# Attention over edges: every gather waits for the gather two ahead of it, on a semaphore of its own

## The chip, the cores and the metric

The kernel runs on one core of a Trainium2 chip. The metric is the time of one execution on the device, in microseconds (us); the time of before is the median of three runs. A profile of one more execution, with its trace, tells what every engine did and when.

## The reference, cut to what matters

The whole program is a graph layer with attention, a dense layer with experts, two more graph layers and a second layer with experts, on 3125 nodes of 256 values. The change touches the attention alone, which runs over 53125 edges (the inputs `src` and `dst`, sorted by `dst`):

```python
Q = (h @ Wq).reshape(n, H, HD)          # H = 8 heads of HD = 32
K = (h @ Wk).reshape(n, H, HD)
V = (h @ Wv).reshape(n, H, HD)
score = jnp.einsum('ehd,ehd->eh', K[src], Q[dst]) / np.sqrt(HD) + edge_bias
m = jax.ops.segment_max(score, dst, num_segments=n)
ex = jnp.exp(score - m[dst])
denom = jax.ops.segment_sum(ex, dst, num_segments=n)
attn = ex / denom[dst]
out = jax.ops.segment_sum(attn[:, :, None] * V[src], dst, num_segments=n)
return out.reshape(n, DIM) @ Wp + bp
```

Every edge needs the row K and V of its source node, and these rows lie in HBM in no order.

## The kernel before

The stages of the program follow one another, each in a block of its own; at the end of a block all engines meet. The stage of this change is the function `attention_edges`. Ahead of it, K and V of all nodes have been written to an HBM table `kv` with 520 float32 values in a row (2080 bytes). The edges are cut into tiles of 128, two tiles make a pair (`GT = 2`), and the pairs are worked through in order in turns of eight (`GTURN = 8`); in this input there are 28 turns, so 224 pairs `u`.

For each pair, five engines each run a loop of their own and meet through semaphores:

- GpSimd (POOL) waits until the row numbers of the pair are there (`idx_ready`), and then issues two gathers (line L949), one for each tile `j`. A gather is an indirect DMA: 128 rows of `kv`, 266 KB, into `kv_pair`. The buffer is one of a ring of eight (`r`). Each gather adds 16 to the semaphore of its ring place, `kv_in[r]`, when its data has landed. A semaphore `tally` is counted up after every wait.
- VectorE (DVE) waits for both gathers of the pair, multiplies K with Q (`qk_prod`, L980), weighs V of the pair before (L959), copies the row numbers of the pair seven ahead (`gather_idx`, L966), adds the products up by head (L986) and adds finished sums into the accumulator (L972).
- ScalarE (ACT) makes the one-hot matrices and the exponentials, TensorE (PE) turns the one-hot matrices (L1050), spreads Q to the edges (L1058) and adds weighed rows up by destination node (L1066).

GpSimd's row numbers are copied seven pairs ahead of the pair that VectorE works on, so up to seven pairs of gathers can be issued ahead of use. Nothing in GpSimd's loop waits for a landing.

Of the kernel before, what the change touches and what calls it, by code (L numbers as in the profile page):

```python
# [38 lines left out]
GT = 2  # L39
GTURN = 8  # L40
# [147 lines left out]
def wait_if(eng, sem, value):  # L188

    if not isinstance(value, int) or value > 0:  # L190
        eng.wait_ge(sem, value)
# [25 lines left out]
def back_of(n, turn):  # L217
# [1 line left out]
    return 16 * TOPK * turn * (1 if n >= TOGETHER else GN)  # L219


SOFTWARE = (["amax_kv_in"] + [f"kv_in{r}" for r in range(GTURN)] +
            [f"scattered{layer}_{g}" for layer, count in ((0, NGRP), (1, UNITS)) for g in range(count)] +
            [f"y_in{n}" for n in range(NT) if n == own_or_first(n)])

# [1 line left out]
def at(i, n=1):  # L227
    return bass.ds(i, n)
# [655 lines left out]
def group_of(nc, engine, table, u):  # L884


    packed, = table_values(nc, engine, table, u, [GPACK * (NT + 1) - 1])
    why = "the chip computed the table within these bounds"
    return (nc.s_assert_within(packed & (GPACK - 1), 0, ET, skip_runtime_bounds_check_because=why),
            nc.s_assert_within(packed >> (GPACK.bit_length() - 1), 0, NT, skip_runtime_bounds_check_because=why))  # L890


def attention_edges(k):
# [9 lines left out]
    RING = GTURN  # L903
    SOON = RING - 1
    with ExitStack() as s:
        def sb(name, shape, dt=F32):
            return s.enter_context(nc.sbuf_tensor(name, shape, dt))

        def sem(name):
            return s.enter_context(nc.semaphore(name))  # L910

        kv = [sb(f"kv_pair{r}", [P, GT, KVW]) for r in range(RING)]
        idx = [sb(f"gather_idx{r}", [P, GT], I32) for r in range(RING)]
# [8 lines left out]
        pQ = [s.enter_context(nc.psum_tensor(f"p_edge_q{q}", [P, GT, 4 * P], F32)) for q in range(2)]  # L922
        pT = [s.enter_context(nc.psum_tensor(f"p_turned{q}", [P, 4, P], F32)) for q in range(2)]
        pA = [s.enter_context(nc.psum_tensor(f"p_sums{q}", [P, 4 * P], F32)) for q in range(2)]
        kv_in, idx_ready = [k[f"kv_in{r}"] for r in range(RING)], sem("idx_ready")
        tally = sem("tally")
        oh_ready, turned, oht_ready, q_ready = sem("oh_ready"), sem("oh_turned"), sem("oht_ready"), sem("q_ready")
        prod_ready, red_ready, exp_ready, wv_ready = (sem("prod_ready"), sem("red_ready"), sem("exp_ready"),
# [4 lines left out]
        def over_pairs_of_tiles(eng, step):  # L933

            turns = eng.value_load(k["GTURNS"][0:1, 0:1], min_val=2, max_val=NG // GTURN - 1)
            for r in range(RING):
                step(r, r, 0, True)
            with eng.Fori(1, turns) as i:
                for r in range(RING):
                    step(RING * i + r, r, i, False)  # L940
            return turns

        @block.gpsimd
        def _(pool):
            def step(u, r, i, first):
                pool.wait_ge(idx_ready, u + 1)
                pool.sem_inc(tally, 1)
                for j in range(GT):
                    pool.indirect_dma_start(kv[r][:, j, :], None, a["kv"], bass.IndirectOffsetOnAxis(  # L949
                        ap=idx[r][:, j:j + 1], axis=0)).then_inc(kv_in[r], 16)  # L950

            over_pairs_of_tiles(pool, step)

        @block.vector
        def _(dve):
            def weigh(u, r):
                dve.wait_ge(exp_ready, u + 1)

                dve.tensor_tensor(wv[r % 4][:, :, 0:D].rearrange("p j (h c) -> p j h c", c=HD),  # L959
                                  kv[r][:, :, QW:KVW].rearrange("p j (h c) -> p j h c", c=HD),  # L960
                                  wv[r % 4][:, :, D:VW].unsqueeze(3).to_broadcast([P, GT, HEADS, HD]),
                                  ALU.mult).then_inc(wv_ready, 1)

            def fetch(u, r):
                t, _ = group_of(nc, ENG.DVE, k["GROUPS"], u)
                dve.tensor_copy(idx[r][:], k["SRC"][:, at(t, GT)]).then_inc(idx_ready, 1)  # L966

            def accumulate(u, q, sums, before):
                _, w = group_of(nc, ENG.DVE, k["GROUPS"], u)
                dve.wait_ge(sums_ready, sums)  # L970
                dve.wait_ge(acc_done, before)
                dve.tensor_tensor(ACC[:, at(w), :], ACC[:, at(w), :], pA[q][:, 0:VWC].unsqueeze(1),  # L972
                                  ALU.add).then_inc(acc_done, 1)

            def step(u, r, i, first):
                q = r % 2
                dve.wait_ge(kv_in[r], 16 * GT * (i + 1))
                dve.wait_ge(q_ready, u + 1)
                wait_if(dve, red_ready, u)
                dve.tensor_tensor(prod[:], kv[r][:, :, 0:QW], pQ[q][:, :, 0:QW], ALU.mult).then_inc(prod_ready, 1)  # L980
                if not (first and r == 0):
                    weigh(u - 1, (r - 1) % RING)
                fetch(u + SOON, (r + SOON) % RING)
                dve.wait_ge(prod_ready, u + 1)
                wait_if(dve, exp_ready, u - 1)
                dve.tensor_reduce(red[q][:].rearrange("p j h -> p (j h)"),  # L986
                                  prod[:].rearrange("p j (h c) -> p (j h) c", c=HD + 1), AX.X,
                                  ALU.add).then_inc(red_ready, 1)
                if not (first and r < 3):
                    accumulate(u - 3, 1 - q, u, u + 1)  # L990

            for v in range(4):
                dve.memset(wv[v][:, :, VW:VWC], 1.0)
            dve.sem_inc(acc_done, 4)
            for u in range(SOON):
                fetch(u, u)
            n = over_pairs_of_tiles(dve, step)
            weigh(RING * n - 1, RING - 1)
            accumulate(RING * n - 3, 1, RING * n, RING * n + 1)
            accumulate(RING * n - 2, 0, RING * n + 1, RING * n + 2)  # L1000
            accumulate(RING * n - 1, 1, RING * n + 2, RING * n + 3)
# [2490 lines left out]
def program(nc, a):  # L3492


    with ExitStack() as life:
# [4 lines left out]

        for name in SOFTWARE:
            k[name] = life.enter_context(nc.semaphore(name))
# [8 lines left out]
        with ExitStack() as gnn:  # L3511
# [4 lines left out]
            with ExitStack() as att:  # L3516
                keep("CF", [P, F_END], F32, att)
                keep("DST", [P, ETP], F32, att)
                keep("SRC", [P, ETP], I32, att)
                keep("BIAS", [P, ETP], F32, att)  # L3520
                keep("FLAG", [P, 1], F32, att)
                keep("MAXRUNS", [1, 2], I32, att)
                keep("GROUPS", [1, NG], I32, att)
                keep("GTURNS", [1, 1], I32, att)
                keep("WTAB", [1, 2 * (NW + 2)], I32, att)
                keep("MOST", [P, 4], F32, att)
                keep("QX", [P, NT + 1, QW], F32, att)
                keep("COUNT", [P, QS], F16, att)
                keep("COUNTF", [P, QS], F32, att)
                keep("NOUGHT", [P, P], F16, att)  # L3530
                keep("SMOD", [P, ETP + CHUNK], F32, att)
                keep("KEY", [P, ETP + CHUNK], F32, att)
                front(k)
                keep("ACC", [P, NT + 1, VWC], F32, att)
                keep("WHERE", [P, NT + 1, P], F32, att)
                adjacency(k)
                attention_max(k)
                attention_edges(k)
                attention_out(k)
# [22 lines left out]
```

## Time and profile before

| | us |
|---|---|
| median of 3 runs (2409.54 to 2411.12) | 2411.05 |
| profiled execution | 2409.27 |
| its span, from first to last instruction | 2407.4 |
| from the first gather of the stage to its last | 428.4 to 996.1 |
| VectorE's part of the stage ends at about | 1008 |

Times in the trace count from the start of the span. An engine's busy time is the time in which it works; an idle stretch is put down to what ended it ("releaser"), and "issue" means that it waited for nothing that the profile shows. For a DMA, the view gives the time from the start of the issuing instruction to the landing, which is the last step of its semaphore.

### The profile page before, as it was taken

The numbers are of one execution on the slowest core, as the hardware profiler recorded it, in microseconds if no ns is written. First come the engines' busy times: TensorE is split into PE (matmuls) and PEld (weight loads), VectorE is DVE, ScalarE is ACT, GpSimd is POOL, SyncE is SP. The second block draws the span as 40 slices with busy tenths as digits, with TensorE's granted clock in tenths as the row PEclk, the third lists the DMA queues.
The fourth block names the chain that finished last, engine by engine and source line by source line (L and its number), as shares of the span: only waits on it lengthen the run. The fifth ranks groups of instructions, "written<-read, shape, count | busy, mean of one in ns | idle before, by whom it ended". The sixth has DMA issues, their size and how long they took to land. (4 is left out here: it accounts for less than half of the span.)

```text
span 2407.4 us, 46762 instructions
## 1 busy us (share of the span) xinstructions
PE 2043.6 (85%) x10923; PEld 1625.0 (67%) x10924; DVE 1430.6 (59%) x3232; ACT 1225.2 (51%) x2528; POOL 868.4 (36%) x865
## 2 busy tenths in 40 slices
PE   7678887788888888869985495599999979999995
PEld 4334444566666666558875384499999968888885
DVE  8679997799999999873445533357434454111111
ACT  3469997677777777522323242254465523322221
POOL 4400000677777777420000767351031213031232
PEclk9889999899999999989995698699999989999998
DMA  4542111677777777410000675334334454665664
GB/s 165 234 187 76 74 74 72 179 209 211 209 210 210 209 210 210 133 46 0 0 0 1 231 216 153 104 104 121 115 101 116 122 188 172 219 211 192 216 229 152
DMA packets 152023, 354.09 MB, mean 147 GB/s; under 512 B 23298, under 2 KB 106695, under 8 KB 147335
## 3 DMA queue, kind: packets, MB, share of 16 engines
q1 hardware_dynamic: 95896, 197.12, 24.4%
q0 software_dynamic: 45520, 145.80, 21.2%
q10 hardware_dynamic: 10528, 10.23, 1.3%
q8 instruction: 37, 0.61, 0.1%
q14 instruction: 42, 0.34, 0.0%
HBM read 275.05 MB, written 78.00 MB: 147 GB/s over the span
## 5 line engine op out<-in xcount | busy, mean ns | idle before, releaser
L949 POOL DMA_INDIRECT kv_pair<-kv,gather_idx x448 | 432.5, 965 | 147.7 <-issue 114.2
L3267 PE MATMUL ge_p<-ge_y_high,ge_counts_wide 128*128 128x256 f32 (+1 forms) x1250 | 323.2, 297 | 3.7 <-ACT ge_counts_wide L2562 1.7
L1058 PE MATMUL p_edge_q<-QX_kept,onehot_turned 128*128 x904 | 261.7, 412 | 66.2 <-ACT onehot_turned L1021 65.8
L3267 PE MATMUL ge_p<-ge_y_low,ge_counts_wide 128*128 128x256 f32 (+1 forms) x1250 | 307.9, 285 | 0.0
L1058 PEld LDWEIGHTS p_edge_q<-QX_kept,onehot_turned 128*128 128x128 f32 x904 | 153.9, 190 | 171.1 <-issue 156.3
L3267 PEld LDWEIGHTS ge_p<-ge_y_high,ge_counts_wide 128*128 128x128 f32 x1250 | 241.9, 194 | 7.7 <-DVE R_kept L2765 2.4
L830 PE MATMUL adj_p<-adj_onehot_src,adj_onehot_key 128*128 128x416 f16 x1200 | 235.9, 348 | 10.3 <-DVE adj_onehot_src L781 5.3
L3267 PEld LDWEIGHTS ge_p<-ge_y_low,ge_counts_wide 128*128 128x128 f32 x1250 | 242.5, 194 | 1.2
L1066 PE MATMUL p_sums<-R_kept 128*128 128x265 f32 x896 | 237.6, 388 | 0.0
L3388 PE MATMUL ge_p<-ge_y,ge_pack 128*128 128x256 f32 x928 | 209.8, 385 | 9.9 <-ACT ge_column_sums L2660 6.2
L2562 ACT CAST ge_counts_wide<-ge_counts 128x1664 fp32r<-128x1664 uint16 (+1 forms) x100 | 152.6, 1527 | 126.3 <-PE ge_p L3267 126.3
L3388 PEld LDWEIGHTS ge_p<-ge_y,ge_pack 128*128 128x128 f32 x928 | 178.9, 193 | 36.3 <-ACT ge_column_sums L2660 7.0
L1010 ACT ACTIVATE dst_distance<-WHERE_kept,DST_kept 128x128 f32 x456 | 158.3, 394 | 67.0 <-issue 66.9
L781 DVE TENSOR_SCALAR adj_onehot_src<-COUNT_kept,SMOD_kept 128x832 f16<-128x832 f16 x500 | 190.6, 448 | 0.0
L3065 DVE TENSOR_SCALAR ge_y<-ge_p,ge_rows 128x256 f32<-128x256 f32 x60 | 29.8, 539 | 255.0 <-DMA ge_rows<-experts 229.3
L830 PEld LDWEIGHTS adj_p<-adj_onehot_src,adj_onehot_key 128*128 128x128 f16 x1200 | 110.7, 99 | 101.2 <-issue 6.8
L980 DVE TENSOR_TENSOR qk_prod<-kv_pair,p_edge_q 128x528 f32<-128x528 f32 x224 | 156.3, 698 | 13.7 <-issue 6.2
L1066 PEld LDWEIGHTS p_sums<-R_kept 128*128 128x128 f32 x896 | 153.4, 191 | 15.1 <-DVE ACC_kept L972 0.3
L986 DVE TENSOR_REDUCE qk_sum<-qk_prod 128x16 f32<-128x528 f32 x224 | 155.4, 694 | 0.2 <-issue 0.2
L959 DVE TENSOR_TENSOR R_kept<-kv_pair,R_kept 128x512 f32<-128x512 f32 x224 | 153.3, 684 | 0.0
L2114 POOL DMA_INDIRECT slots_in<-R_kept,SLOT x50 | 54.3, 1085 | 257.3 <-DVE R_kept L2180 243.0
L2660 ACT ACTIVATE ge_hidden<-ge_p,ge_pack 128x256 f32<-128x256 f32 x120 | 56.6, 473 | 157.4 <-PE ge_p L3388 157.4
(576 smaller groups left out, 3854.8 us busy)
## 6 DMA issues: line engine op xcount, KB each, us to landing
ge_pack<-experts SPq DMA_DIRECT2D x29, 2052.0 KB, 8.8
ge_counts<-adj SPq DMA_DIRECT2D x400, 104.0 KB, 2.3
adj<-adj_counts SPq DMA_DIRECT2D x100, 208.0 KB, 1.9
experts_rows<-slots_in SPq DMA_DIRECT2D x30, 256.0 KB
ge_column_sums<-slots_in SPq DMA_DIRECT2D x30, 256.0 KB, 6.4
slots_out<-experts_y ACTq DMA_DIRECT2D x29, 256.0 KB, 2.8
kv_pair<-kv,gather_idx POOLq DMA_INDIRECT x448, 3.7
slots_in<-R_kept SPq DMA_DIRECT2D x2, 3328.0 KB, 13.2
```

Of the source, the lines that this page charges most:

```text
L781: ins = dve.tensor_scalar(ohs[p][:, c, :], count[:], column(smod, t + c), None, ALU.is_equal)
L830: mm = pe.matmul(pA[p][:, c, 0:QS // 2], ohk[p][:, n, :], ohs[p][:, n, c * (QS // 2):(c + 1) * (QS // 2)], start=False, stop=False)
L949: pool.indirect_dma_start(kv[r][:, j, :], None, a["kv"], bass.IndirectOffsetOnAxis(ap=idx[r][:, j:j + 1], axis=0)).then_inc(kv_in[r], 16)
L959: dve.tensor_tensor(wv[r % 4][:, :, 0:D].rearrange("p j (h c) -> p j h c", c=HD), kv[r][:, :, QW:KVW].rearrange("p j (h c) -> p j h c", c=HD),
L980: dve.tensor_tensor(prod[:], kv[r][:, :, 0:QW], pQ[q][:, :, 0:QW], ALU.mult).then_inc(prod_ready, 1)
L986: dve.tensor_reduce(red[q][:].rearrange("p j h -> p (j h)"), prod[:].rearrange("p j (h c) -> p (j h) c", c=HD + 1), AX.X, ALU.add).then_in ...
L1010: ins = act.activation(dist[q][:, j, :], where[:, at(w), :].squeeze(1), ACT.Square, scale=-1.0, bias=column(k["DST"], t + j))
L1058: mm = pe.matmul(pQ[q][:, j, 0:QW], oht[q][:, j, :], QX[:, at(w), :].squeeze(1), start=True, stop=True)
L1066: mm = pe.matmul(pA[q][:, 0:VWC], oh[r][:, j, :], wv[r % 4][:, j, :], start=(j == 0), stop=(j == GT - 1))
L2562: act.copy(wide[g % 2][:, 0:cols], raw[g % RING].rearrange("p q s -> p (q s)")[:, 0:cols]).then_inc(wide_ready, 1)
L3267: mm = pe.matmul(bank[:, off:off + D], wide[parity][:, j * P:(j + 1) * P], part[:, at(m), :].squeeze(1), start=opening and off == 0 and pa ...
L3388: mm = pe.matmul(pH[c][:, 0:BT], pack[b][:, lo:lo + P], tT[b][:, d, :], start=(d == 0), stop=(d == KD - 1))
```

## The change

Each of the two gathers of a pair gets a semaphore of its own (`kv_in[r][j]` in place of `kv_in[r]`). Ahead of gather `j` of a pair, GpSimd now waits until gather `j` of the pair before has landed: that is the gather two ahead of it in order. VectorE waits for two semaphores where it waited for one. The number of gathers, their order, their sizes and their buffers are as before.

```diff
-SOFTWARE = (["amax_kv_in"] + [f"kv_in{r}" for r in range(GTURN)] +
+SOFTWARE = (["amax_kv_in"] + [f"kv_in{r}_{j}" for r in range(GTURN) for j in range(GT)] +
...
-        kv_in, idx_ready = [k[f"kv_in{r}"] for r in range(RING)], sem("idx_ready")
+        kv_in = [[k[f"kv_in{r}_{j}"] for j in range(GT)] for r in range(RING)]
+        idx_ready = sem("idx_ready")
...
                 pool.wait_ge(idx_ready, u + 1)
-                pool.sem_inc(tally, 1)
                 for j in range(GT):
+                    if r > 0:
+                        pool.wait_ge(kv_in[r - 1][j], 16 * (i + 1))
+                    elif not first:
+                        pool.wait_ge(kv_in[RING - 1][j], 16 * i)
+                    pool.sem_inc(tally, 1)
                     pool.indirect_dma_start(kv[r][:, j, :], None, a["kv"], bass.IndirectOffsetOnAxis(
-                        ap=idx[r][:, j:j + 1], axis=0)).then_inc(kv_in[r], 16)
+                        ap=idx[r][:, j:j + 1], axis=0)).then_inc(kv_in[r][j], 16)
...
-                dve.wait_ge(kv_in[r], 16 * GT * (i + 1))
+                for j in range(GT):
+                    dve.wait_ge(kv_in[r][j], 16 * (i + 1))
```

GpSimd's instructions in the loop over turns, before, from the first pair of a turn on (`kv_pair0` is the buffer of ring place 0, `idx_ready` the semaphore of the row numbers):

```order
L949 DMA kv_pair0<-kv,gather_idx0 128x520 [waits idx_ready]
L949 DMA kv_pair0<-kv,gather_idx0 128x520
L946 REGISTER_ALU
L949 DMA kv_pair1<-kv,gather_idx1 128x520 [waits idx_ready]
L949 DMA kv_pair1<-kv,gather_idx1 128x520
```

The same place after the change:

```order
L952 REGISTER_ALU [waits idx_ready]
L954 DMA kv_pair0<-kv,gather_idx0 128x520 [waits kv_in7_0]
L954 DMA kv_pair0<-kv,gather_idx0 128x520 [waits kv_in7_1]
L947 REGISTER_ALU
L950 ISA [waits idx_ready]
L954 DMA kv_pair1<-kv,gather_idx1 128x520 [waits kv_in0_0]
L954 DMA kv_pair1<-kv,gather_idx1 128x520 [waits kv_in0_1]
L947 REGISTER_ALU
L954 DMA kv_pair2<-kv,gather_idx2 128x520 [waits idx_ready,kv_in1_0]
L954 DMA kv_pair2<-kv,gather_idx2 128x520 [waits kv_in1_1]
```

No gather has moved in the order; each has now a wait for the landing of the gather that stands two rows of gathers above it. The wait is carried by the counting of `tally` just ahead of the gather.

## Rows read from the trace of the kernel before

**Rows 1.** The page: busy time, share of the span and instructions of each engine.

```profile
PE 2043.6 (85%) x10923; PEld 1625.0 (67%) x10924; DVE 1430.6 (59%) x3232; ACT 1225.2 (51%) x2528; POOL 868.4 (36%) x865
```

**Rows 2.** Windows: stretch, its length, busy time by engine, TensorE clock, DMA share, GB/s.

```profile
93.00:147.00 54.00, 25.21 (x116) 11.73 (x117) 32.10 (x52) 20.50 (x23) 12.23 (x3) 0.72 0.87 365
414.00:434.00 20.00, 7.76 (x22) 4.59 (x23) 7.19 (x24) 6.33 (x16) 5.91 (x7) 0.50 0.21 53
434.00:1008.00 574.00, 507.21 (x2244) 361.99 (x2243) 519.31 (x1120) 440.62 (x1345) 428.10 (x444) 1.00 0.75 207
```

**Rows 3.** Waits from 440 to 995 us: total us, times, longest.

```profile
POOL kv_pair L949 <- issue: 112.4, 369, 0.3
POOL kv_pair L949 <- DVE gather_idx L966: 21.0, 69, 0.3
DVE qk_prod L980 <- DMA kv_pair<-kv,gather_idx: 1.7, 3, 1.2
```

**Rows 4.** Timeline of GpSimd: first gather and the last two (start, duration).

```profile
428.36 0.95 POOL L949 DMA_INDIRECT kv_pair<-kv,gather_idx  x1 [11.53 <-DVE gather_idx L966]
...
994.86 0.95 POOL L949 DMA_INDIRECT kv_pair<-kv,gather_idx  x1 [0.31 <-issue]
996.11 0.95 POOL L949 DMA_INDIRECT kv_pair<-kv,gather_idx  x1 [0.30 <-issue]
```

**Rows 5.** Tile view of kv_pair: landing of all 448 gathers.

```profile
DMA to landing us min/median/max: 3.4/3.7/5.6
```

**Rows 6.** The same view, the first gather alone, then the second alone.

```profile
DMA to landing us min/median/max: 3.4/3.4/3.4
...
DMA to landing us min/median/max: 3.5/3.5/3.5
```

**Rows 7.** Timeline of all engines at the start of the stage.

```profile
427.38 0.17 DVE L966 COPY gather_idx<-SRC_kept 128x2 int32 x1 [0.54 <-issue]
...
432.12 0.94 POOL L949 DMA_INDIRECT kv_pair<-kv,gather_idx  x1 [0.30 <-issue]
...
435.83 0.71 DVE L980 TENSOR_TENSOR qk_prod<-kv_pair,p_edge_q 128x528 f32<-128x528 f32 x1 [1.04 <-DMA kv_pair<-kv,gather_idx]
```

**Rows 8.** Chain that ended last, at its end: start, us, what.

```profile
2383.62 2.15 DMA slots_out<-ge_z
...
2385.97 0.76 issue
2386.73 0.98 POOL ge_back L2717
```

**Rows 9.** Timeline where a scatter of GpSimd starts after VectorE.

```profile
1323.52 2.83 DVE L2180 TENSOR_SCALAR R_kept<-X_kept,RSTD_kept,NMR_kept 128x256 f32<-128x256 f32 x8 [0.54 <-PEq L1710]
...
1324.26 1.03 POOL L2114 DMA_INDIRECT slots_in<-R_kept,SLOT  x1 [242.36 <-DVE R_kept L2180]
```

**Rows 10.** Source views: landing of 50 gathers of L2132, of 50 of L2717.

```profile
DMA to landing us min/median/max: 2.7/3.2/4.6
...
DMA to landing us min/median/max: 2.7/2.9/7.9
```

**Rows 11.** Timeline of TensorE: the stage's matmuls near its start, and in its middle.

```profile
430.61 0.69 PE L1050 MATMUL p_turned<-C_kept,R_kept 128*128 128x128 f32 x2 [0.62 <-ACT R_kept L1015]
431.12 2.12 PE L1058 MATMUL p_edge_q<-QX_kept,onehot_turned 128*128 x4
...
599.94 1.15 PE L1058 MATMUL p_edge_q<-QX_kept,onehot_turned 128*128 x4 [0.51 <-ACT onehot_turned L1021]
600.93 0.38 PE L1050 MATMUL p_turned<-C_kept,R_kept 128*128 128x128 f32 x2
601.15 1.06 PE L1066 MATMUL p_sums<-R_kept 128*128 128x265 f32 x4
```

**Rows 12.** Timeline at the end of the stage.

```profile
1000.87 0.70 DVE L980 TENSOR_TENSOR qk_prod<-kv_pair,p_edge_q 128x528 f32<-128x528 f32 x1
...
1008.49 0.22 POOL L1263 COPY EDGES_IN_kept<-ACC_kept 128x25 f32<-128x25 f32 x1 [11.43 <-POOLq L905]
```

## The prediction

> **What bounds the kernel now.** I read the page first, for the shares of the engines. GpSimd is busy for only 36% of the span [rows 1], so on the page it looks far from being a limit. But a share of the whole span says nothing on one stage, so the second view is that of windows. In the stage of the change, from 434 to 1008 us, the four compute engines are busy for 441 to 507 us (TensorE 507.2, VectorE 519.3, ScalarE 440.6) and GpSimd for 428 us of 574; the DMA engines are busy for 0.75 of the time and TensorE's clock is at its full level, 1.00 [rows 2].
>
> Third, the waits of the stage. GpSimd's gathers wait 112.4 us in 369 pieces for nothing that the profile shows, none longer than 0.3 us, and 21.0 us for row numbers, again never over 0.3 us [rows 3]. So 0.3 us is just the distance that stands between two gathers in any case, and with 0.95 us for the instruction itself a gather takes 1.25 us of GpSimd, as the last two show (994.86 to 996.11) [rows 4]. A pair cannot be faster than 2.50 us. The pairs do take this: the first gather of pair 0 starts at 428.36 and that of pair 223 at 994.86, so 566.5 us for 223 steps, 2.54 us each [rows 4]. The stage runs at the pace at which GpSimd can issue gathers, and TensorE and VectorE (507.2 and 519.3 us for 224 pairs, 2.26 and 2.32 us each) run just inside it.
>
> Fourth, the landing. From the start of a gather to its landing the median is 3.7 us [rows 5]. That is longer than a pair takes, so at any time about three gathers (3.7 / 1.27) are under way. It costs nothing now, because the gathers are issued well ahead of use: VectorE waits for a landing 1.7 us in the whole stretch [rows 3]. This is the latency that the change lays open.
>
> **The change, part by part.**
>
> *The wait in GpSimd.* Gather j of a pair may start only when gather j of the pair before has landed. So there are two chains, one of the gathers j = 0 and one of the gathers j = 1, and in each of them a step is: start of a gather, its landing, GpSimd sees the semaphore, start of the next. The two chains lie beside each other, since a gather needs GpSimd for 1.25 us only. The time of a pair becomes landing + restart, and 223 such steps follow one another.
>
> *Landing.* With two gathers under way the queues are emptier than now. The nearest rows are the first two gathers of the stage, which start into idle DMA queues: 3.4 and 3.5 us [rows 6]. With the queues full it is 3.7 [rows 5]. The second chain always has one gather ahead of it, like the second gather, so I take 3.45. The bounds: below, the median of 3.2 us of the gathers of the expert layer, which move rows of 256 values where these have 520 [rows 10]; above, the loaded 3.7. VectorE's view agrees with the whole length: it starts on the second pair at 435.83, 3.71 us after its second gather started at 432.12 [rows 7].
>
> *Restart.* No gather of the trace waits on a landing of another one, but the chain at the end of the program shows the same thing after a store: the store is issued at 2383.62 and has landed 2.15 us later, at 2385.77; the last queue instruction that waits is over at 2385.97; then 0.76 us pass until the gather starts at 2386.73 [rows 8]. The 0.20 us between landing and that end hold three queue instructions. Here one stands in between (the count of `tally`), for which I take 0.04 us. So 0.80 us. The start of the stage says the same: the first row numbers are ready at 427.38 + 0.17 = 427.55, the first gather starts at 428.36, 0.81 us later [rows 4, 7]. Between gathers that follow without a wait it is 0.30, because GpSimd's sequencer works ahead; a wait on a landing takes this away. One row has less: the first of eight VectorE operations (2.83 us, so 0.35 each) ends at about 1323.87 and a scatter starts at 1324.26, 0.39 us [rows 9]. There the wait sits on the DMA itself, with no counting in front; here it is on the count, so I take 0.80 and keep 0.39 for a rival.
>
> *Sum of the stage.* 3.45 + 0.80 = 4.25 us for a pair; 223 × 4.25 = 947.8 us where it is 566.5 now: +381.3.
>
> *What is queued behind the wait.* On GpSimd only the further gathers; there is no other work in this block. VectorE waits for them, and through it ScalarE and TensorE. VectorE's own work, 2.32 us a pair, lies under the 4.25 us. Row numbers cannot come late: they are copied seven pairs ahead of the pair that VectorE is on.
>
> *The second wait of VectorE, the registers, the eight more semaphores.* One more queue instruction a pair on VectorE and two more on GpSimd, under 0.1 us each as the pieces between 2385.77 and 2385.97 are [rows 8]. VectorE has 1.9 us of slack in each new pair, and GpSimd's arithmetic is done while it waits. Zero; if the cover were gone, 224 × 0.1 = 22 us.
>
> *The end of the stage.* Now the last gather starts at 996.11 and lands some 3.7 us later, at 999.8, but VectorE starts on the last pair at 1000.87 because it runs behind [rows 4, 12]. Afterwards VectorE is never behind: −1.1 us. The rest, up to 1008.49, stays.
>
> *Total.* The profiled execution took 2409.27 us, 1.9 more than its span. 2409.27 + 381.3 − 1.1 = 2789.5; the median of the runs shown is 1.8 above the profiled one: 2791.
>
> The Trainium skill has a rule that speaks against the change: "DMA: Bandwidth & Descriptors", section "Rules for kernel authors", advises to issue a DMA early and wait on its semaphore late, so that the fixed cost overlaps. By that rule the time goes up, as the rows say. The same page, section "Anatomy of one DMA", gives a fit of about 2.0 us plus bytes over 436 GB/s, an estimate of 2.6 us for 266 KB; the rows have 3.4 for the same thing, so the measured 3.4 to 3.5 stands in the sum. By the page's fit a pair would take 3.4 us and the whole some 2603 us.
>
> **The rivals.**
>
> *Landing stays at the loaded 3.7.* For it: the median of 448 gathers. Against: the first two. A pair takes 4.5 us: 223 × 4.5 − 566.5 = +437, 2847 in all. Unequal landings of the two chains, which GpSimd issues in order, can add some 0.05 a pair, 11 us.
>
> *Quick restart, 0.39 us.* For it: rows 9. A pair takes 3.84 us, +289.8, 2700 in all.
>
> *Short landing, 2.7 us*, the shortest of the smaller gathers [rows 10]. A pair takes 3.5 us, +214, 2624 in all. Against it stands that no gather of this table landed under 3.4.
>
> *TensorE becomes the bound.* TensorE's work of 2.26 us in 4.25 us leaves it busy for 0.53 of the time. In a stretch where it was busy for 25.2 of 54 us the granted clock was 0.72 on average, and in the 20 us at the start of the stage, with 7.8 us of work, it was at its lower level, 0.50 (1.2 GHz) [rows 2]. There two turns of the one-hot take 0.69 us and the four matmuls of Q 2.12, against 0.38 and 1.15 at the full 2.4 GHz; the sums, 1.06 at full level, would take about 1.95 by the same ratio [rows 11]. That is 4.76 us a pair, over 4.25: +495, 2905 in all, were the clock low throughout. Against it: at that pace TensorE is busy all the time, and with 0.88 busy in today's stage the clock was granted in full. So I expect a clock that goes to and fro, up to seven pairs of backlog that takes up the slow stretches, and little of this in the time. "TensorE: Matmul & The Clock Gate", section "What's actually happening", in the Trainium skill says as much: the clock is held low by default and activity releases it.
>
> *Not slower.* One mechanism: gathers that have fewer others beside them land so much sooner that the wait is over before GpSimd is free. The point from which it decides is a landing of 2.54 − 0.80 = 1.74 us. 0.95 us of this is GpSimd's own instruction, and the shortest landing of any gather shown is 2.7. Or the wait never binds, by its counts: but 16 × (i + 1) on place r − 1, and 16 × i on place 7, is just the pair before. The time would then be 2411. Something that makes it faster than that has at most VectorE's 1.7 us to gain, which is under 0.2% (4.8 us), about what a measurement can tell from no change.
>
> **How the numbers follow.** Forecast as summed, with landings from 3.2 to 3.6 us: 0.74. Loaded landing: 0.10. Low clock: 0.05. Quick restart: 0.04. Short landing: 0.04. Not slower: 0.03, of it 0.02 the same and 0.01 faster. Slower by over 0.2%: 0.97. The low end of the range is the forecast with a landing of 3.2 (4.0 us a pair, +325.5, 2735); the high end the loaded landing with its 11 us on top, 2860. Both hold 0.84.
>
> **What would show it.** Gathers of one pair to the next 4.25 us apart; landing 3.4 to 3.5; GpSimd's gathers idle some 2.3 us a pair (about 520 us in all), ended by the landing of kv_pair; qk_prod waiting for kv_pair for about 1.9 us a pair, 400 us in all, where it waited 1.7; the stage's transfer rate from 207 down to about 125 GB/s; the clock in the stage under 1.00. All other stages are as long as before. I am wrong if restart is not 0.80, if landing falls well under 3.4, or if VectorE waits for TensorE in place of the gathers.

## The result, and the profile after

The changed kernel takes 2804.59 us (median of 8 runs, 2801.68 to 2806.09) against 2410.73 for the kernel before: a ratio of 1.1625, with a 95% interval of 1.1607 to 1.1644. It is slower by some 394 us; forecast were 2791 us and a range of 2735 to 2860.

The windows of the stage, after (columns as in [rows 2]):

```profile
434.00:1404.00 970.00, 622.56 (x2247) 431.77 (x2246) 522.76 (x1122) 446.67 (x1348) 449.32 (x447) 0.86 0.46 123
```

The stage lasts 970 us where it lasted 574 [rows 2]. VectorE and ScalarE have about as much work in it as before (522.8 and 446.7 us where 519.3 and 440.6 stood); GpSimd is busy for 449.3 where it was 428.1, though it issues the same gathers. The transfers run at 123 GB/s in place of 207, and TensorE's granted clock is 0.86 on the mean.

The waits from 440 to 1390 us, after (who, for what, total us, times, longest):

```profile
DVE qk_prod L986 <- DMA kv_pair<-kv,gather_idx: 437.2, 220, 4.3
POOL kv_pair L954 <- DMA kv_pair<-kv,gather_idx: 373.7, 216, 2.7
```

GpSimd now waits for landings, which it never did [rows 3], and VectorE's 1.7 us of waiting for a landing [rows 3] have become 437.2. The first gather and the last two, from GpSimd's timeline after:

```profile
429.20 0.95 POOL L954 DMA_INDIRECT kv_pair<-kv,gather_idx  x1 [11.56 <-DVE gather_idx L971]
...
1388.79 0.94 POOL L954 DMA_INDIRECT kv_pair<-kv,gather_idx  x1 [0.56 <-issue]
1391.90 1.43 POOL L954 DMA_INDIRECT kv_pair<-kv,gather_idx  x1 [2.17 <-DMA kv_pair<-kv,gather_idx]
```

From 429.20 to 1388.79 there are 223 steps of 4.30 us, where 223 steps of 2.54 stood [rows 4]. 223 × 4.30 − 566.5 = +393 us: the whole loss lies in this stage, and the rest of the program is as long as it was. From the stage's end at 1402.87 to the end of the span at 2802.8 it is 1399.9 us; before it was 1398.9 [rows 12].

The gathers of the stage, after (first as a group of the lines view: busy us, mean ns of one, idle us before them and what ended it; then the landings of the tile view):

```profile
L954 POOL DMA_INDIRECT kv_pair<-kv,gather_idx x448 | 451.7, 1008 | 524.0 <-DMA kv_pair<-kv,gather_idx 375.9 <-issue 135.6 <-DVE gather_idx L971 12.5
...
DMA to landing us min/median/max: 3.2/3.4/4.4
```

The landing has fallen from 3.7 [rows 5] to 3.4, and GpSimd sits idle for 524.0 us before gathers, close to the 520 that were forecast. The 135.6 us of it that stand under "issue" are waits for a landing too, nearly all: in 215 of these 228 waits the landing came while GpSimd was still in the gather before. But a gather now holds GpSimd for 1008 ns on the mean where it was 965, and that was in no term of the sum. The experiments from e5 on are about this.

### The profile page after: what moved, and what is told of

Its sections match the earlier page's. It is cut to its first block and busy times, and to the rows that moved or that the text cites. A ratio compares the mean times of both kernels' runs of the same rounds, so it can differ in the third digit from the quotient of the medians.

```text
span 2802.8 us, 47263 instructions
## 1 busy us (share of the span) xinstructions
PE 2158.2 (77%) x10923; PEld 1694.2 (60%) x10924; DVE 1433.0 (51%) x3232; ACT 1230.5 (44%) x2528; POOL 887.8 (32%) x865
## 5 line engine op out<-in xcount | busy, mean ns | idle before, releaser
L954 POOL DMA_INDIRECT kv_pair<-kv,gather_idx x448 | 451.7, 1008 | 524.0 <-DMA kv_pair<-kv,gather_idx 375.9
L1064 PE MATMUL p_edge_q<-QX_kept,onehot_turned 128*128 x904 | 306.2, 469 | 345.0 <-DVE qk_prod L986 344.2
L1064 PEld LDWEIGHTS p_edge_q<-QX_kept,onehot_turned 128*128 128x128 f32 x904 | 175.6, 216 | 474.1 <-issue 453.2
L1036 ACT ACTIVATE R_kept<-qk_sum,BIAS_kept 128x8 f32<-128x8 f32 x448 | 110.4, 293 | 435.6 <-DVE qk_sum L992 435.6
L1072 PE MATMUL p_sums<-R_kept 128*128 128x265 f32 x896 | 297.1, 464 | 0.3 <-DVE R_kept L964 0.3
L1072 PEld LDWEIGHTS p_sums<-R_kept 128*128 128x128 f32 x896 | 190.6, 236 | 26.5 <-issue 0.7
```

Of the source, the lines that this page charges most:

```text
L1064: mm = pe.matmul(pQ[q][:, j, 0:QW], oht[q][:, j, :], QX[:, at(w), :].squeeze(1), start=True, stop=True)
L1072: mm = pe.matmul(pA[q][:, 0:VWC], oh[r][:, j, :], wv[r % 4][:, j, :], start=(j == 0), stop=(j == GT - 1))
```

## The experiments

The theory: in this stage one pair takes the longer of GpSimd's own 2.50 us and of (landing + restart) × 2 / d, where d is how far back the gather lies for which a gather waits. The rivals: the waits or the new semaphores themselves cost something at any distance; or it is the low clock of TensorE; or more gathers in flight would bring nothing.

**e1_sems_only: the two semaphores without the wait.** Against the changed kernel:

```diff
                 pool.wait_ge(idx_ready, u + 1)
+                pool.sem_inc(tally, 1)
                 for j in range(GT):
-                    if r > 0:
-                        pool.wait_ge(kv_in[r - 1][j], 16 * (i + 1))
-                    elif not first:
-                        pool.wait_ge(kv_in[RING - 1][j], 16 * i)
-                    pool.sem_inc(tally, 1)
```

> One semaphore for each gather and two waits on VectorE, but no wait for a landing on GpSimd. Theory (the cost is landing plus restart, laid open by GpSimd's wait): as before the change, 2411 us within 0.2%, 2.54 us a pair. Rival (the second semaphore and VectorE's second wait cost something): 224 pairs times some 0.1 us, 2433 us.

Measured: 2413.89 us, ratio to before 1.0006 (0.9993 to 1.0018). The semaphores and VectorE's second wait cost nothing that can be measured; the wait on GpSimd is the whole loss.

**e2_ahead4, e3_ahead3, e4_ahead1: another distance.** The wait looks back d gathers in place of two (here 3):

```diff
-                    if r > 0:
-                        pool.wait_ge(kv_in[r - 1][j], 16 * (i + 1))
+                    back, slot = divmod(GT * r + j - 3, GT)
+                    if back >= 0:
+                        pool.wait_ge(kv_in[back][slot], 16 * (i + 1))
                     elif not first:
-                        pool.wait_ge(kv_in[RING - 1][j], 16 * i)
+                        pool.wait_ge(kv_in[RING + back][slot], 16 * i)
```

> GpSimd waits for the gather four ahead in place of two. Theory: four gathers share one landing and restart of 4.3 us, 2.15 us a pair, which is less than the 2.54 us that GpSimd needs anyway: 2411 us within 0.3%. Rival (any wait in front of a gather takes GpSimd's lead away, 0.78 us of restart in place of 0.30 each time): 448 times 0.48 us more, 2626 us.

> GpSimd waits for the gather three ahead. Theory: a landing and restart of 4.3 us for every three gathers, 2.87 us a pair, 223 times 0.33 us more than before: 2484 us. Rival (any wait takes the lead away, whatever the distance): 2626 us, the same as with four. Rival (few gathers in flight bring little, the step is set by something else): 2411 us.

> GpSimd waits for the gather just before: one in flight at a time. Theory: 3.4 us of landing and 0.78 us of restart for every gather, 8.36 us a pair, 5.82 more than before, 223 times: 3709 us, the transfer rate of the stage some 64 GB/s. Rival (a gather that is alone lands much sooner, at 2.7 us): 6.96 us a pair, 3397 us.

The tile view of kv_pair for d = 1, then 3, then 4 (instruction time in ns; first and last start; landing):

```profile
L955 POOL DMA_INDIRECT kv_pair<-kv,gather_idx x448: 944/944/1441, 428.1 to 2310.4; - x150
DMA to landing us min/median/max: 3.2/3.4/4.2
```

```profile
L955 POOL DMA_INDIRECT kv_pair<-kv,gather_idx x448: 940/944/1440, 428.9 to 1093.7; - x150
DMA to landing us min/median/max: 3.3/3.6/4.6
```

```profile
L955 POOL DMA_INDIRECT kv_pair<-kv,gather_idx x448: 940/946/1346, 428.9 to 1012.2; - x150
DMA to landing us min/median/max: 3.3/3.7/5.0
```

A step is (last start − first start) / 447; times d it is what one gather takes from its start to the start of the one that waited for it:

| d | time, us (ratio to before) | step, us | step × d | median landing |
|---|---|---|---|---|
| 1 | 3722.48 (1.5426, 1.5401 to 1.5452) | 4.21 | 4.21 | 3.4 |
| 2, the change | 2804.59 (1.1625, 1.1607 to 1.1644) | 2.154 | 4.31 | 3.4 |
| 3 | 2507.63 (1.0396, 1.0378 to 1.0413) | 1.487 | 4.46 | 3.6 |
| 4 | 2425.22 (1.005, 1.0035 to 1.0065) | 1.305 | 5.22 | 3.7 |
| no wait, e1 | 2413.89 | 1.271 | | 3.7 |

The first three are one law, landing plus some 0.8 us, divided by d; at 4 GpSimd's own 1.25 us takes over. A rival with a price for each wait would have made all four alike. The misses are instructive. With d = 3 I had carried over 4.30, but the landing rises with the number under way (3.6), and 24 us were missing. With d = 4 I expected nothing and it is 0.5%, 15 us of stage against e1 (583.3 against 568.3). GpSimd's group of lines splits them, e2 first, then e1:

```profile
L955 POOL DMA_INDIRECT kv_pair<-kv,gather_idx x448 | 440.6, 983 | 155.5 <-DMA kv_pair<-kv,gather_idx 100.5 <-issue 34.4 <-DVE gather_idx L972 20.7
```

```profile
L950 POOL DMA_INDIRECT kv_pair<-kv,gather_idx x448 | 433.1, 967 | 147.7 <-issue 111.8 <-DVE gather_idx L967 35.9
```

7.8 us are idle time, 7.5 are gathers that take longer in GpSimd. The loaded landing of 3.7 with 0.8 of restart leaves only 0.5 us to the 5.0 us that four gathers take, and landings reach up to 5.0.

**e5_copy_late and e6_copy_act: what makes gathers long.** In the changed kernel 59 of the 448 gathers take 1.43 us of GpSimd, all the others 0.94, and each of the 59 had VectorE's copy of row numbers in it, starting 0.52 us after its own start. (Some 160 of the short ones had it in them as well, 0.70 us after their start.) e5 moves the call of `fetch`, which makes the copy, behind the reduction; e6 gives the copy to ScalarE. Both take out the first line, and e6 adds the others:

```diff
-                fetch(u + SOON, (r + SOON) % RING)
...
+                ahead, _ = group_of(nc, ENG.Activation, k["GROUPS"], u + SOON)
+                act.copy(idx[(r + SOON) % RING][:], k["SRC"][:, at(ahead, GT)]).then_inc(idx_ready, 1)
```

> The changed kernel, with VectorE's copy of the row numbers moved from ahead of its reduction (qk_sum) to behind it, some 0.7 us later. In the changed kernel 59 of 448 gathers take 1.43 us of GpSimd in place of 0.94 and land at 3.86 us in place of 3.41, each with that copy starting 0.52 us into them. Theory (the copy holds GpSimd up): it falls outside the gathers, the 59 go to nearly none, 2804 minus 59 times 0.45 over 2, 2791 us. Rival (the long gathers come from the turn of the loop or from somewhere else): 59 remain, 2804 us.

> The changed kernel, with the copy of the row numbers made by ScalarE in place of VectorE. Theory (only VectorE's copy holds GpSimd up): no gather over 1.2 us, landing 3.41 on the mean, 2791 us. Rival (any engine's write of row numbers, or the loop's turn, does it): long gathers remain, 2804 us.

Measured: e5 2805.89 us, still 59 long gathers; e6 2783.05 us, 7 long ones. The theory of the copy fell with e5: the copy had gone to 1.14 us after the start and nothing changed. e6 does not show the copy as the cause either, since it shifts VectorE's other operations against the gathers too; but it showed the price: 52 gathers fewer, 0.48 us each, is 25.1 us, and the stretch from the first gather to the last shrinks from 962.7 to 937.9 us, by 24.8. My price of half was wrong, since all 59 are second gathers of a pair, on one chain, and add up.

**e7_filler: TensorE's clock.** Eight more transposes a pair on TensorE, whose result nobody reads:

```diff
                 pe.wait_ge(acc_done, u + 3)
+                for _ in range(FILL):
+                    pe.transpose(pA[q][:, 3 * P:4 * P], ident, ident)
```

> The changed kernel, with eight more transposes of a constant a pair on TensorE, about 1.5 us of work whose result nobody reads, so that its clock is granted in full. Theory (the low clock is hidden under the landings): clock 0.98 to 1.00 in the stage in place of 0.86, time the same, 2804 us within 10. Rival (the low clock lengthens pairs, 4.30 us on the mean where the quickest take 4.1): 223 times 0.2 us less, 2760 us.

Measured: 2807.79 us. The window of the stage:

```profile
434.00:1390.00 956.00, 701.12 (x3977) 555.29 (x3977) 515.51 (x1108) 442.43 (x1334) 448.24 (x445) 0.99 0.46 124
```

The clock is at 0.99 in place of 0.86 and the time is the same: the low clock lay under the landings.

**e8_sems_copy_act: a version that was to beat both.** e1 with the copy on ScalarE as in e6.

> A semaphore for each gather, no wait for a landing on GpSimd, and the copy of the row numbers on ScalarE: a version that may beat both. Theory (GpSimd sets the pace at 1.25 us a gather, and what is over 2.50 us a pair comes from VectorE's copy and late row numbers): 2.50 us a pair, 223 times 0.04 less than before, 2402 us. Rival (ScalarE, with 0.25 us more a pair, becomes late for TensorE and VectorE): 2411 to 2440 us.

Measured: 2451.24 us, ratio 1.0164 (1.015 to 1.0177). That is slower than the theory said, and above the rival's range too; and the rival's reason, that TensorE and VectorE would set the pace, does not hold. A group of lines and a piece of the timeline:

```profile
L950 POOL DMA_INDIRECT kv_pair<-kv,gather_idx x448 | 468.9, 1047 | 147.8 <-issue 134.7 <-DVE gather_idx L967 12.2 <-ACT gather_idx L1030 0.9
```

```profile
701.44 0.69 DVE L960 TENSOR_TENSOR R_kept<-kv_pair,R_kept 128x512 f32<-128x512 f32 x1
701.75 1.20 POOL L950 DMA_INDIRECT kv_pair<-kv,gather_idx  x1 [0.30 <-issue]
703.25 0.95 POOL L950 DMA_INDIRECT kv_pair<-kv,gather_idx  x1 [0.30 <-issue]
```

GpSimd still runs without a break, at 2 × (1.047 + 0.305) = 2.70 us a pair: its gathers have become longer, with VectorE's copy gone. The gather that starts 0.31 us after VectorE's weighing of V takes 1.20 us; the next one, which meets none, 0.95. I went through all gathers of the ten traces that stood by then, those of before and after included. A gather that starts x us after the weighing does, x between 0.04 and 0.55, takes about 0.95 + (0.55 − x); one that starts up to 0.15 ahead of it, or later than 0.55, takes 0.95. In the changed kernel (timeline of VectorE and GpSimd):

```profile
905.43 0.94 POOL L954 DMA_INDIRECT kv_pair<-kv,gather_idx  x1 [1.63 <-DMA kv_pair<-kv,gather_idx]
905.53 0.69 DVE L964 TENSOR_TENSOR R_kept<-kv_pair,R_kept 128x512 f32<-128x512 f32 x1
...
909.43 0.69 DVE L964 TENSOR_TENSOR R_kept<-kv_pair,R_kept 128x512 f32<-128x512 f32 x1
909.51 1.43 POOL L954 DMA_INDIRECT kv_pair<-kv,gather_idx  x1 [1.61 <-DMA kv_pair<-kv,gather_idx]
```

0.10 us ahead of the weighing a gather is short; 0.08 after it, 1.43 us.

The trace of the changed kernel also shows why only second gathers are held. The landing of a pair's second gather releases both GpSimd's next second gather, which starts 0.78 us after it, and VectorE's product, which the weighing follows. In the held cases the product starts 0.08 us after the landing and the weighing 0.70, just ahead of the gather; in nearly all others they start about 0.25 and 0.88 us after it, and the gather comes first. Why VectorE starts now sooner and now later stays open.

**e9_weigh_late and e10_sems_weigh_late: the weighing elsewhere.** On VectorE the reduction goes first, then the weighing and the copy; e9 in the changed kernel, e10 in e1:

```diff
-                if not (first and r == 0):
-                    weigh(u - 1, (r - 1) % RING)
-                fetch(u + SOON, (r + SOON) % RING)
                 dve.wait_ge(prod_ready, u + 1)
                 wait_if(dve, exp_ready, u - 1)
                 dve.tensor_reduce(red[q][:].rearrange("p j h -> p (j h)"),
...
+                if not (first and r == 0):
+                    weigh(u - 1, (r - 1) % RING)
+                fetch(u + SOON, (r + SOON) % RING)
```

> The changed kernel, with VectorE's weighing of V (R_kept from kv_pair, two inputs from SBUF) and the copy moved behind the reduction. In the runs so far a gather that starts 0.05 to 0.5 us after the start of that weighing takes 0.95 us plus what is left up to about 0.55 us after it; all others take 0.95. Theory (the weighing holds GpSimd's gather up): with the weighing 0.7 us later no gather starts in that stretch, none takes over 1.2 us, landing 3.38 on the mean, and the time falls as it did with the copy on ScalarE, to 2783 us. Rival (the turn of the loop or ScalarE does it): 59 long gathers, 2804 us.

> The kernel with a semaphore for each gather and no wait for a landing on GpSimd, with the weighing moved in the same way. Theory (GpSimd sets the pace; the held gathers, 0.965 us on the mean in place of 0.946, are part of what is over 2.50 us a pair): 2.50 to 2.52 us a pair, 2402 to 2407 us. Rival (the weighing now comes late for the sums and TensorE waits for it, or other gathers start in the held stretch): 2411 to 2450 us.

Measured: e9 2772.61 us, the longest gather 1184 ns; e10 2401.56 us (2400.38 to 2401.83), ratio to before 0.9951 (0.9938 to 0.9965). The tile view of e9, then the group of lines of e10:

```profile
L954 POOL DMA_INDIRECT kv_pair<-kv,gather_idx x448: 940/944/1184, 428.1 to 1359.1; - x150
```

```profile
L950 POOL DMA_INDIRECT kv_pair<-kv,gather_idx x448 | 425.6, 950 | 147.8 <-issue 93.2 <-DVE gather_idx L967 54.5
```

In e10 GpSimd's gathers take 425.6 us where e1 has 433.1, 7.5 us less, and its idle time is the same (147.8 and 147.7). From the first gather to the last it is 560.9 us where e1 has 568.3: the gain in this stretch is the held gathers, and GpSimd sets the pace. e10 is 0.5% faster than the kernel before, little but clear of the interval, and far faster than the changed one.

Seven gathers, two in e9 and five in e10, still start within 0.55 us after the weighing in its new place, and all seven are held on the same slope. The longest of e9:

```profile
536.09 0.68 DVE L964 TENSOR_TENSOR R_kept<-kv_pair,R_kept 128x512 f32<-128x512 f32 x1
536.41 1.18 POOL L954 DMA_INDIRECT kv_pair<-kv,gather_idx  x1 [0.30 <-issue]
```

0.32 us after the weighing's start, the slope gives 0.95 + 0.23 = 1.18 us. No other gather of these two traces takes more than 1.0 us.

## Why the prediction was right, point by point

*What bounds the stage.* Right. GpSimd's issue of gathers set the pace: e1 leaves it as it was, and e8 and e10 move the stretch from the first gather to the last by just what the gathers take longer or shorter in GpSimd (against e1, +35.9 us for +35.8, and −7.4 for −7.5). The 0.04 us by which a pair took more than 2.50, which the prediction passed over, are mostly held gathers: in the trace of before 66 of the 448 start in the stretch in which the weighing holds them, and the mean is 0.965 us in place of 0.945.

*Landing and restart open up.* Right, and d = 1 to 3 show it as a law. The landing that I took from the first two gathers, 3.45, was slightly long: 3.38 on the mean over the trace of e6, where hardly a gather is held. The restart of 0.80 measured 0.78 in most steps and 0.81 on the mean there, from each landing to the start of the gather two later. The row with 0.39 [rows 9] was rightly left aside: no restart after a landing came as quickly. That a wait on the DMA itself, without the count of `tally` between, would restart faster was not tried.

*The sum.* This is the step that was mis-sized. 4.25 us a pair stood in it, 4.30 was measured. Two errors against each other: without the held gathers a pair takes 4.303 − 59 × 0.483 / 223 = 4.175 us, 17 us less in the stage than I had; and the held gathers, of which the prediction said nothing, add 28.5. Net 12 us. The end of the stage was wrong too, by 1.5 us: −1.1 stood for it, but the last gather, a held one, starts 3.11 us after the one before it where it was 1.25, and from the first gather of the last pair to the end of the stage it is 14.1 us where it was 13.6. With 0.84 us of a later start and 1.0 in the rest these are the 15 us between the sum's 380.2 and the span's 395.4. That the forecast came within 14 us is thus in part luck: the sum had a landing that was slightly long in place of a term that it did not have.

*What was costed at nothing.* Right for the semaphores and VectorE's second wait (e1).

*The rivals.* The loaded landing of 3.7 did not come with two under way, but does with four. The low clock came (0.86, going to and fro between its two levels in the trace) and cost nothing that shows (e7), as argued. The short landing of 2.7 did not come: even alone, with d = 1, a gather lands at 3.4. "TensorE: Matmul & The Clock Gate" of the Trainium skill, section "What's actually happening", lets activity release a clock that is low by default; e7 agrees, with 0.99 under more work against 0.86.

## What to carry to other kernels

An engine whose instruction only starts a transfer looks cheap as long as it runs ahead; a wait for a landing on it turns the latency into the pace, at (landing + restart) / (number allowed in flight). So size the number in flight from the trace before such a wait is put in: here 4.5 us over 1.25 us is 3.6, four still cost 0.5%, and three cost 4%. A semaphore for each transfer cost nothing by itself here (e1) and doesn't need the wait.

## What the runs showed of the hardware that was not expected

A gather of GpSimd is held up by a VectorE operation with two inputs from SBUF (128x512 float32, 0.69 us) that has started just before it: up to 0.51 us (1.46 us in e8 and e10), less by as much as the gather starts later, and nothing from 0.55 us on. A gather that starts first isn't held. The Trainium skill's "SBUF — State Buffer", section "SBUF: two separate sides", says that a VectorE operation with two SBUF inputs and a GpSimd operation that reads SBUF lock each other out of a shared port: whichever starts first has it for its whole instruction. The traces agree where the weighing starts first, with 1.43 us against 0.94. The other direction doesn't show: in the changed kernel 159 weighings start about 0.1 us after a gather, and they take 0.68 to 0.69 us like the others. That it is this port which holds the gathers is the page's account; the runs show the delay alone.

That it is the weighing, and no other operation that moves with it, rests on the slope over all twelve traces, and on four runs that part it from its neighbours. e5 moved the copy alone, without effect. In e8 VectorE makes no copy in its loop, and 207 gathers take more than 1.0 us, all of them on the slope. In e9 and e10 the weighing stands behind the reduction, some 0.8 us later after the product, and the seven gathers that start just after it are held by the same rule. That two inputs from SBUF are what matters was not tried by itself.

Why e9 is another 10 us below e6 stays open in part. Between their traces there are 16.4 us: 7.1 lie behind the stage, where the two kernels are the same, and 6.9 between the first gather and the last. Of these 6.9, seven held gathers that e9 has not make up 3.4.
